# Identity products on TensorE ahead of four waits of a gated cross-attention block

**Trace summary.** One profiled execution on the slowest core, in us unless ns is written; L12 is line 12 of the kernel. 1 busy time (PEld: TensorE's weight loads), 2 busy tenths in 40 slices (PEclk: granted clock), 3 DMA queues, 4 the chain that ended last, 5 costly groups with the idle time before them and its releaser, 6 DMA issues.

```text
span 744.6 us, 16175 instructions; the slowest of 8 cores (734.1 to 744.6 us)
## 1 busy us (share of the span) xinstructions
PE 622.5 (84%) x6506; PEld 451.0 (61%) x6506; DVE 399.3 (54%) x941; ACT 277.1 (37%) x521; POOL 244.8 (33%) x347
## 2 busy tenths in 40 slices
PE   6999896898988999899988888989975996656655
PEld 5777774687865758777777667777754432222223
DVE  2778883587875212677676846877664231010112
ACT  1545543245444232454554323664631321111110
POOL 2165447313864312343443323221013431121112
PEclk9999998599999999999999989999995897576579
DMA  7980000000030000000000009600006899999991
GB/s 215 281 307 7 1 2 0 1 2 1 1 114 1 0 1 1 1 2 2 3 2 3 3 4 317 246 1 3 1 2 236 267 324 347 348 347 347 345 341 65
DMA packets 12074, 83.66 MB, mean 112 GB/s; under 512 B 3392, under 2 KB 4800, under 8 KB 7360
## 3 DMA queue, kind: packets, MB, share of 16 engines
q1 hardware_dynamic: 8128, 80.65, 32.1%
q0 software_dynamic: 2560, 1.06, 0.6%
q10 hardware_dynamic: 1312, 0.92, 0.5%
HBM read 79.99 MB, written 1.05 MB: 109 GB/s over the span
## 4 chain that ended last, share of the span: by engine, by line
PE 50%; DMA 17%; DVE 13%; issue 11%; ACT 5%; POOL 4%; ACTq 0%; DVEq 0%; POOLq 0%
DMA weights_early<-in_experts 10%; DMA expert_slot<-in_experts 6%; PE ps L1305 4%; PE ps L866 4%; PE ps L938 4%; PE ps L1842 4%; PE ps L1831 4%; PE ps L930 4%; DVE nm L1146 3%; PE ps L979 2%; PE ps L1251 2%; DVE probs L1151 2%; ACT wide L1450 2%; PE ps L2063 2%; PE ps L2044 2%
## 5 line engine op out<-in xcount | busy, mean ns | idle before, releaser
L2145 DVE COPY o_part<-ps 128x256 f32<-128x256 f32 x32 | 13.6, 425 | 115.9 <-PE ps L2063 109.8
L2012 POOL DMA_DIRECT2D o_all<-o_part x64 | 32.1, 506 | 120.7 <-DVE o_part L2145 120.5
L1146 DVE TENSOR_REDUCE nm<-ps 128x8 f32<-128x1024 f32 x48 | 58.5, 1219 | 18.4 <-PE ps L930 18.2
L930 PEld LDWEIGHTS ps<-kT,qm 32*128 32x128 f32 x768 | 48.6, 193 | 21.6 <-issue 21.6
L1151 DVE TENSOR_TENSOR probs<-ps,nm 128x1024 f32<-128x1024 f32 x48 | 58.8, 1224 | 1.7
L930 PE MATMUL ps<-kT,qm 32*128 32x128 f32 x768 | 57.9, 290 | 0.0
L300 POOL TENSOR_TENSOR veps<-mv,const 128x1 f32<-128x1 f32 x48 | 11.0, 229 | 141.8 <-DVE mv L295 134.5
L938 PE MATMUL ps<-const,probs 128*128 128x128 f32 x384 | 53.5, 286 | 3.5 <-ACT probs L1055 3.4
L1055 ACT ACTIVATE probs<-probs 128x1024 f32<-128x1024 f32 x48 | 49.7, 1056 | 14.0 <-DVE probs L1151 14.0
L938 PEld LDWEIGHTS ps<-const,probs 128*128 128x128 f32 x384 | 46.1, 148 | 7.3 <-ACT probs L1055 5.9
L1108 ACT COPY probs<-ps 128x1024 f32<-128x1024 f32 x48 | 48.0, 1027 | 6.4 <-PE ps L938 6.0
(11 more groups left out here) (272 smaller groups left out, 1424.3 us busy)
## 6 DMA issues: line engine op xcount, KB each, us to landing
weights_early<-in_experts SPq DMA_DIRECT2D x12, 2048.0 KB, 27.8
expert_slot<-in_experts SPq DMA_DIRECT2D x8, 2048.0 KB, 41.7
wide<-in_experts SPq DMA_DIRECT2D x3, 2048.0 KB, 32.8
weights_mid<-in_experts SPq DMA_DIRECT2D x3, 2048.0 KB, 36.2
after_slot<-in_experts SPq DMA_DIRECT2D x3, 2048.0 KB, 40.5
groups_slot<-in_experts SPq DMA_DIRECT2D x3, 2048.0 KB, 42.3
weights_early<-in_weights SPq DMA_DIRECT2D x1, 2377.5 KB, 28.5
weights_early<-in_weights SPq DMA_DIRECT2D x1, 2180.0 KB, 17.6
```

The lines of the kernel that those rows point to most:

```text
L930: last = pe.matmul(ps[:, g, j * P:(j + 1) * P], qm[rows, s, j % 2, j // 2, :], kT[rows, s, j // 2 % KEY_TILES[a], :], start=False, stop=Tr ...
L1146: dve.tensor_reduce(most, scores, AX.X, ALU.max).then_inc(S["max_done"], 1)
L2012: eng.dma_start(o_all[CT * t + e:CT * t + e + 1, :, :], o_part[CT * t:CT * t + NB, i:i + 1, :])\
```

**Starting point.**

| | before |
|---|---|
| time, median of 3 (lowest to highest) | 748.11 us (746.86 to 752.49) |
| the profiled execution's own time | 746.44 us |
| span of its slowest core, the one profiled (all cores) | 744.6 us (734.1 to 744.6) |
| granted TensorE clock, mean of each core | 0.899 to 0.921 |
| busy: TensorE / VectorE / ScalarE / GpSimd | 84% / 54% / 37% / 33% |
| chain that ended last: TensorE / DMA / VectorE / issue | 50% / 17% / 13% / 11% |
| DMA in the last eight slices of 18.6 us | 324, 347, 348, 347, 347, 345, 341, 65 GB/s |

**Task.**

```python
x = x + tanh(g_xattn[0]) * xattn_0(layernorm(x), ctx_1024)
x = x + tanh(g_ffn[0]) * ternary_ffn(layernorm(x))   # x_int = clip(round(x / scale)); x_int * scale @ (w - 1).T + bias
x = x + tanh(g_xattn[1]) * xattn_1(layernorm(x), ctx_1024)
...
x = x + tanh(g_ffn[3]) * moe_3(layernorm(x))

def moe_3(x):                                        # x: samples, 128 tokens, 256
    probs = softmax(x @ gate_w.T + gate_b, axis=-2)  # over the tokens
    vals, idx = top_k(probs.T, 8)                    # 8 tokens for each of 32 experts
    merged = einsum('bked,bke->bed', tok, vals)      # tok: the tokens at idx
    h = gelu([merged, 1] @ w1)                       # w1, w2: one pair for each expert
    o = [h, 1] @ w2
    return zeros_like(x).at[idx].add(o * vals)
```

**Modification.** A helper `keep_clock` multiplies the identity by itself n times, 128 columns each, into a bank of PSUM that nothing reads. It is called in four places: 12 times ahead of the wait for quantised tokens in steps k = 7 and k = 8 (the samples 5 and 6), 16 times ahead of the turning of the second choice group, and 12 times ahead of the wait for the moved outputs of the experts.

```diff
@@ tern_turn
             m = k - 2
             if not exists(m):
                 return
+            if k in (NB - 1, NB):
+                keep_clock(pe, 7, 12)
             pe.wait_ge(S["tern_step"], tern_steps(m, QUANTISED))
             pe.wait_ge(S["q_ready"], projected_by(k))
             pe.wait_ge(S["k_ready"], projected_by(k))
             for t in range(KT):
                 last = pe.transpose(ps[:, 5, t * P:(t + 1) * P], t_xn[:, m % 2, t * P:(t + 1) * P], ident[:, :])
             last.then_inc(S["tern_turned"], 1)
+
+        def keep_clock(pe, bank, n):
+
+            for i in range(n):
+                pe.matmul(ps[:, bank, D:D + P], ident, ident, start=True, stop=True)
@@ group_transpose
             done = NG * (st // 4)
+            if st == 7 and g == 1:
+                keep_clock(pe, 7, 16)
             pe.wait_ge(S["xn_ready"], at(st, 0) + GROUP * (g + 1))
@@ experts_pe
             over_experts(pe, step)
 
+            keep_clock(pe, 0, 12)
             pe.wait_ge(mk_moved, 16 * TILES * GROUP)
             for queue, parts in MOVES.items():
```

**Outcome.** Run time stayed within half a per cent, down by 0.4%.

The kernel with the change takes 744.77 us (median of 16 runs, 741.8 to 784.0) against 747.92 us before (16 runs, 744.15 to 797.69). The ratio is 0.996, with a 95% interval of 0.9943 to 0.9977: faster by about 3 us, 0.4%. Some executions of either kernel ran longer with the cores of one die at a lower clock; the medians and ranges here hold them, the ratios do not.

What follows compares the result with a forecast made beforehand. The prediction saw recoverable time at half clock behind four waits, with the end hanging on DMA after the choice group's merges. Gains of 1.4, 2 and 3 us summed to 6.4 off 748.1, giving 741.7 us, between 735.5 and 747.5.

Steps and rivals of the forecast that it cites:

- 1.4 us at the end: Wait before the last products: twelve products at full clock fit into 3.63 us, and the last products lose 1.4 us.
- 2 us at the choice: Second choice group: sixteen products about fill the 5.49 us wait; faster turning and logits move the end, taken as 2 us.
- 3 us at the token turnings: Steps 7 and 8: net gain of 3 us, step 7's twelve hidden in a 4.34 us wait, step 8's on the path.
- The doubt that the clock would outlive the short waits up to the merges: Choice group: merges would give more if the clock outlived the short waits between, which the prediction doubted; no size given.
- Net, with a little gained behind step 7, I take 3 us.: Token turnings: step 8's twelve cost 2.8 to 5.5 us; TensorE's 12.54 us behind becomes 6.5, held to about 9 by VectorE.

**Why the prediction was right in sign and wrong in size.**

The forecast was 741.7 us, 6.4 less than before; measured were 744.8 us and a ratio of 0.996, 3 us less. The sum had three terms: 1.4 us at the end, 2 us at the choice, 3 us at the token turnings. The third was wrong, and it is most of what the result lacks.

The main cause of the measured gain, by the traces, is the end. There TensorE waits 3.6 us for the experts' outputs to be moved. Before, the clock had fallen by the time they came, and the last eight products, the last work of TensorE, took 5.08 to 6.73 us on 24 cores in three executions without identity products there, 5.96 on the mean. With twelve in the wait (2.94 us, at full clock) they took 3.69 us on each of 40 cores in five executions. That is 2.3 us of the 3, on every core, with nothing behind to take it back but VectorE's additions and the store. The term was put at 1.4 because the one core read, with 5.12 us, was among the quick ones. From the start of these products to the core's last instruction it took 9.4 us on the mean of the 24 cores and 7.2 on that of the 40, and the two kinds do not overlap (8.4 us at least, 7.9 at most). With the end's products alone the ratio was 1.0003 (0.9955 to 1.0051), too coarse to show or to refute 0.3%, and the mean span of the eight cores, over the runs that this ratio rests on, fell by 0.7 us (95% interval ± 1.4); with the end's and the choice's together it fell by 3.7 us (± 1.2). So the cause stands on the traces, and how the gain in time divides between end and choice is not settled.

The choice gave what its mechanism promised, a little less than the 2 us: the turning of the second group fell from 1.97 to 1.09 us and the logits with it. So the load of the tenth expert, which waits for the merges and restarts the stream of loads, came 18.4 us after that of the eighth in place of 19.7, on 27 of 32 cores in four executions (18.2 to 18.4); on five it was 16.7 to 16.8, since a merge also ran at full clock there, and the mean over the 32 was 18.1. The doubt that the clock would outlive the short waits up to the merges was right: the second merge took 3.62 or 3.63 us on all of them, as before. That a delay there reaches the end is shown: with 64 products in place of 16 the way from the eighth load to the tenth grew by 8.5 us, and that from the eighth load to the last products by 7.6 us. How much of the gain of 1.6 us arrived is less sure. From the eighth load to the last products the mean was 178.0 us in three executions without products at the choice and 177.4 in four with them, 0.6 us, while the way behind the tenth load varied from 157.5 to 160.1 us between executions for no reason found here.

The step that failed is the turnings: "Net, with a little gained behind step 7, I take 3 us." It reckoned that twelve products at step 8, where there is no wait, cost 2.8 to 5.5 us and cut the stretch of 13 us at half clock behind them to about 9. Two things were wrong with it.

First, the sizes of the terms were fair, but the net does not follow from them: 4 us back for 2.8 to 5.5 us paid is about nothing, and so it came out even on a core at half clock. The twelve took 4.2 us on the slowest core with the change, most of it at half clock. From the turning behind them to the scores behind the turning of sample 7 it then took 10.3 us with TensorE at full clock: 8.48 us of work, and 1.84 us of waits for ScalarE (0.46, 0.88 and 0.50 us, the last two for the probabilities of the softmax). Together that is 14.5 us, where the profiled core before took 14.8.

Second, that core was not all cores. In the same execution before, three of the eight had the full clock at this place with no help and took the same 10.3 us; over 32 cores in four executions without products there the mean was 13.0 us. With the twelve it was 14.4 us over 16 cores in two executions, so step 8 cost 1.4 us on the mean. Step 7's twelve, in a wait that hides them, brought 1.1 us: from the turning of sample 5 to where step 8's products begin it took 12.2 us, against 13.35 to the turning of sample 6 in four executions without any. From the turning of sample 5 to the scores behind the turning of sample 7 that makes 26.65 us with both and 26.33 with neither: 0.3 us lost for 3 hoped for, which is less than the four executions without them differ among themselves (26.0 to 26.9), so what is shown is that the 3 us were not gained. With step 8's twelve taken out of the change the same stretch took 24.4 us, and the mean span of a core was 5.3 us (± 1.7) less than before, against 3.7 (± 1.2) with neither. By the stretch, step 7's twelve were worth having and step 8's were not; the spans point the same way without parting the two. With the turnings' products alone the kernel stood at 0.998 (0.9923 to 1.0038) of the time before, its mean span 0.4 us longer (± 1.4), and without them, choice and end kept, at 0.9943 (0.9896 to 0.9991).

So the sum as measured: 2.3 us at the end, 0.6 to 1.6 at the choice, 0.3 lost at the turnings, 2.6 to 3.6 us together; the ratio of 0.996 says 3.0 (1.7 to 4.3).

The Trainium skill, "TensorE: Matmul & The Clock Gate", section "What's actually happening", says that the slow clock is the default and that activity releases it. The trace agrees at step 8, where the granted clock was 0.62 over the twelve and 1.00 behind them. The same section says that how many products run slow at the start differs from run to run of one kernel. The traces show a like difference further on: all kernels without the turnings' products are the same program up to there, and core 0 passed the stretch behind the turning of sample 6 in 15.0 us in the execution of the kernel before and in 10.3 in that of the kernel with the end's and the choice's products.

**What to carry to other kernels.**

Products that only keep TensorE's clock up pay where they fit inside a wait that something else ends, with real products of TensorE right behind that wait on the path; where there is no wait they cost their own time, which here was as much as they gave on the core that was read and 1.4 us more on the mean of the cores. Look at all cores, not at the slowest alone, before a stretch at half clock is priced: on some the clock may be full already, and then the products are pure loss. Behind the wait, ask what the faster engine runs into: here 1.84 us of the 10.3 at full clock were waits for ScalarE.

**What the runs showed of the hardware that was not expected.**

- Equal programs on equal shapes had different clocks at the same place, core by core: behind the turning of sample 6, with no identity products, 10.3 us on 9 of 32 cores and 10.95 to 15.0 on the others.
- Two stretches of work did not bring the clock back. On the profiled core before, the two merges (16 products of 32 columns each) kept TensorE busy for 3.66 and 3.62 us of two windows of 3.7 us, and the clock was 0.50 in both. Why is not shown. This is the first of the two windows:

```profile
570.30:574.00 3.70, 3.66 (x17) 3.60 (x17) 1.38 (x9) 0.00 (x0) 1.29 (x2) 0.50 0.41 173
```

- From the scores behind the turning of sample 7 to the eighth load, where no kernel here was changed, the mean ran from 405.8 us (before) to 409.1 us (the change). The 409.1 is of one execution, and the two other kernels with products at the turnings had 407.2 and 405.9, so it is not put down to the change.
- The loads' stream ran at 342 to 349 GB/s on the profiled core with the change, in the five full slices of its page from 614 to 706 us. The Trainium skill, "HBM Reference", section "Specifications (TRN2)", gives about 358 GB/s for each of two cores that share a memory and stream together; that agrees, but that the sharing sets the pace was not tried, and with step 8's twelve left out one later slice had 373 GB/s.
